# Second feed-forward block: rows handled in batches of four tiles, products in three rounded-and-residual terms

**Profile.** The page is one execution under the profiler, slowest core; times in us unless marked ns, Lnnn a source line. Parts: engine busy times, 40 slices in busy tenths (PEclk is TensorE's granted clock), DMA queues, the critical chain, the costliest instruction groups (busy, mean ns, idle before and its releaser), DMA issues. The chain is left out here.

```text
span 3713.6 us, 50037 instructions
## 1 busy us (share of the span) xinstructions
PE 3120.2 (84%) x14297; PEld 2402.3 (65%) x14329; DVE 2092.0 (56%) x5097; ACT 1850.3 (50%) x4896; POOL 1185.2 (32%) x3421
## 2 busy tenths in 40 slices
PE   7737775777777767777999998999999999999977
PEld 5426665666666656664444444888888888888743
DVE  3369888988888879867311112444343343434445
ACT  3499997899999979931100102232323222232211
POOL 1187775677777757710000000101001010010100
PEclk9855555555555555556999999999999999999988
DMA  5600000000000000002000000000000000000000
GB/s 169 185 26 18 18 26 10 18 18 26 18 18 18 18 18 18 1 33 95 23 0 0 0 0 34 18 28 11 17 11 17 28 11 17 11 17 12 1 30 28
DMA packets 84914, 99.04 MB, mean 27 GB/s; under 512 B 4932, under 2 KB 62664, under 8 KB 82144
## 3 DMA queue, kind: packets, MB, share of 16 engines
q1 hardware_dynamic: 84708, 97.11, 8.1%
HBM read 67.73 MB, written 29.36 MB: 26 GB/s over the span
## 5 line engine op out<-in xcount | busy, mean ns | idle before, releaser
L932 ACT ACTIVATE a_junk_act<-a_exps,a_thr 128x256 bf16<-128x256 f32 (+2 forms) x1536 | 922.8, 613 | 1.1 <-POOL a_thr L879 1.1
L683 PEld LDWEIGHTS a_ps_o<-v_all,a_pT 128*128 128x128 f32 x2560 | 573.4, 333 | 14.4 <-ACT x_all L953 7.6
L683 PE MATMUL a_ps_o<-v_all,a_pT 128*128 (+1 forms) x2560 | 561.5, 366 | 11.4 <-ACT a_pT L945 11.4
L1550 POOL TENSOR_TENSOR a_probs<-a_probs,a_rinv 128x1024 f32<-128x1024 f32 x64 | 121.5, 1899 | 1117.7 <-DVE a_rinv L1576 1117.7
L642 PE MATMUL a_ps_s<-a_kT,a_qT 64*128 64x384 f32 (+3 forms) x512 | 146.1, 617 | 372.1 <-ACT a_exps L914 359.1
L642 PEld LDWEIGHTS a_ps_s<-a_kT,a_qT 64*128 64x128 f32 x512 | 69.3, 296 | 430.0 <-ACT a_exps L914 399.6
L1373 PE MATMUL a_ps_p<-a_xT_high,a_w_low 128*128 128x512 f32 (+1 forms) x768 | 316.7, 412 | 6.9 <-DVE a_w_low L1561 6.9
L1489 ACT ACTIVATE a_probs<-a_probs 128x1024 f32<-128x1024 f32 x64 | 67.9, 1061 | 497.6 <-DVE a_probs L1569 497.6
L932 ACT ACTIVATION_READ_ACCUMULATOR a_junk_act<-a_exps,a_thr 128x1 f32 x1536 | 306.4, 200 | 0.0
L1602 DVE TENSOR_TENSOR x_all<-a_ps_y,x_all 128x512 f32<-128x512 f32 (+1 forms) x128 | 88.6, 692 | 379.9 <-PE a_ps_y L1455 379.9
L1376 PE MATMUL a_ps_p<-a_xT_high,a_w_high 128*128 128x512 f32 (+1 forms) x768 | 301.2, 392 | 0.0
(11 more groups left out here) (217 smaller groups left out, 6308.8 us busy)
## 6 DMA issues: line engine op xcount, KB each, us to landing
qT_scratch<-p_turned SPq DMA_DIRECT2D x32, 512.0 KB, 3.5
a_qT<-qT_scratch SPq DMA_DIRECT2D x64, 256.0 KB, 2.7
a_loaded<-in_w1T SPq DMA_DIRECT2D x8, 1536.0 KB, 6.3
kT_scratch<-p_turned SPq DMA_DIRECT2D x16, 512.0 KB, 4.7
a_kT<-kT_scratch SPq DMA_DIRECT2D x32, 256.0 KB, 3.6
a_loaded<-in_wo1T SPq DMA_DIRECT2D x8, 1024.0 KB, 4.8
xT_all<-in_qw_gu SPq DMA_DIRECT2D x4, 1376.0 KB, 5.9
p_xT<-in_xT SPq DMA_DIRECT2D x16, 256.0 KB, 2.7
```

The source lines that it names most:

```text
L683: last = nc.tensor.matmul(ps_o[:, col + j * HD0:col + (j + 1) * HD0], pT[:, bank, j * P:(j + 1) * P], v_all[:, i, kb, :], start=(x == 0 an ...
L932: last = nc.scalar.activation(junk_act[:, c, j, 0:L], exps[u][:, j, col:col + L], ACT.Sign, bias=thr[:, u, j:j + 1], scale=-1.0, accum_out ...
```

**Starting point.**

| what | value |
|---|---|
| time, median of 3 runs | 3714.6 us (3713.62 to 3716.12) |
| the profiled execution's own time | 3715.39 us |
| its span | 3713.6 us |
| granted TensorE clock, mean of the span | 0.776 |
| TensorE busy over the span | 3120.2 us (84%) |
| VectorE busy over the span | 2092.0 us (56%) |
| first weight load of this block issued | 3543.39 us after the span's start |
| last of the loads that open it landed | 3549.62 us |

**Task.**

```python
x = _layernorm(x + _L1_attn_ref(x, ...), axis=-1)
x = _layernorm(x + _L1_ffn_ref(x, ...), axis=-1)

def _L1_ffn_ref(x, W_up, gate_w, expert_bias, lora_A, lora_B):
    logits = x_flat @ gate_w.T + expert_bias          # 4 experts
    top1 = jnp.argmax(logits, axis=-1)
    one_hot = jax.nn.one_hot(top1, E, dtype=x_flat.dtype)
    base_out = jnp.einsum('bth,oh->bto', x, W_up)     # 512 x 512
    z = jnp.einsum('nh,erh->ner', x_flat, lora_A)     # 4 x rank 8
    d = jnp.einsum('ner,ehr->neh', z, lora_B) * SCALE
    delta = jnp.einsum('neh,ne->nh', d, one_hot)
    return base_out + delta.reshape(B, T, H)
```

**Modification.** The block runs by batches of four tiles, written out in full. The mean, the square root and the reciprocal of the first normalisation, the choice of the expert and the transposition of the coordinates are done once for four tiles. The weights and the transposed rows are split into a rounded fp32r part (ScalarE) and a residual (VectorE), and every fp32 product of rows with weights becomes three fp32r products: residual times rounded, rounded times residual, rounded times rounded. The gate and low-rank columns stand beside `W_up` in one tile. `ps_y` has three buffers and the output rows four. The expert's product stays in fp32. TensorE has an order of its own, in which the transposes and coordinates of the next batch stand between the products of this one. The core of the diff, without the removed lines (the functions that they make up are above):

```diff
+        w = m.sbuf("w", [P, KC, D + NZ])
+        w_high = m.sbuf("w_high", [P, KC, D + NZ], F32R)
+        w_low = m.sbuf("w_low", [P, KC, D + NZ], F32R)
+        wb = m.sbuf("wb", [P, D])
...
+        ps_y = m.psum("ps_y", [P, YB, D])
         ps_z = m.psum("ps_z", [P, 2, 512])
...
+        ps_zT = m.psum("ps_zT", [P, 512])
...
+            sp.dma_start(w[:, :, D:], a["wzT"].rearrange("(k p) n -> p k n", p=P)).then_inc(wz_in, 16)
+            sp.dma_start(bias[:], a["bias"].partition_broadcast(P)).then_inc(wz_in, 16)
+            sp.dma_start(w[:, :, 0:D], a["w_upT"].rearrange("(k p) n -> p k n", p=P)).then_inc(wz_in, 16)
+            for t in range(TT):
+                sp.dma_start(wb[t * E1 * RK:(t + 1) * E1 * RK, :], a["lora_BT"]).then_inc(w_in, 16)
...
             def turn(b, t):
...
+                n = b * TT + t
+                pe.wait_ge(normed, n + 1)
+                if n >= 2:
+                    pe.wait_ge(xT_out, n - 1)
+                for k in range(KC):
+                    last = nc.tensor.transpose(ps_n[:, n % 2, k * P:(k + 1) * P], x_view[:, b, t, k * P:(k + 1) * P], ident[:])
+                last.then_inc(turned, 1)
+            def terms(b, t, k, cols):
+                high, low = (x[:, b % 2, t, k * P:(k + 1) * P] for x in (xT_high, xT_low))
+                return (low, w_high[:, k, cols]), (high, w_low[:, k, cols]), (high, w_high[:, k, cols])
+            def coordinates(b, t):
+                if t == 0 and b >= 2:
+                    pe.wait_ge(z_out, b - 1)
+                pe.wait_ge(xT_out, b * TT + t + 1)
+                for k in range(KC):
+                    for x, (rows, weights) in enumerate(terms(b, t, k, slice(D, D + NZ))):
+                        last = nc.tensor.matmul(zw[:, b % 2, t, :], rows, weights, start=(t == 0 and k == 0 and x == 0),
+                                                stop=(k == KC - 1 and x == 2), skip_group_check=True)
+                if t == TT - 1:
+                    last.then_inc(z_done, 1)
+            def turn_z(b):
+                pe.wait_ge(z_out, b + 1)
+                if b >= 1:
+                    pe.wait_ge(zT_out, b)
+                nc.tensor.transpose(ps_zT[:, 0:P], z[:, b % 2, :, :, :].rearrange("p t e r -> p (t e r)"), ident[:])\
+                    .then_inc(z_turned, 1)
             def base(b, t):
...
+                n = b * TT + t
+                if n >= YB:
+                    pe.wait_ge(summed, n - YB + 1)
                 for k in range(KC):
...
+                    for x, (rows, weights) in enumerate(terms(b, t, k, slice(0, D))):
+                        nc.tensor.matmul(ps_y[:, n % YB, :], rows, weights, start=(k == 0 and x == 0), stop=False)
             def expert(b, t):
...
+                n = b * TT + t
+                rows = slice(t * E1 * RK, (t + 1) * E1 * RK)
+                pe.wait_ge(zT_out, b + 1)
+                nc.tensor.matmul(ps_y[:, n % YB, :], zT[rows, b % 2, :], wb[rows, :], start=False, stop=True)\
+                    .then_inc(y_done, 1)
+            for t in range(TT):
+                turn(0, t)
+            pe.wait_ge(w_split, 1)
+            for t in range(TT):
+                coordinates(0, t)
+            pe.wait_ge(w_in, 16 * TT)
+            for b in range(NB):
+                ahead = b + 1 < NB
+                base(b, 0)
+                turn_z(b)
+                base(b, 1)
+                expert(b, 0)
+                if ahead:
+                    turn(b + 1, 0)
+                    turn(b + 1, 1)
+                expert(b, 1)
+                base(b, 2)
+                if ahead:
+                    coordinates(b + 1, 0)
+                    coordinates(b + 1, 1)
+                    turn(b + 1, 2)
+                    turn(b + 1, 3)
+                expert(b, 2)
+                base(b, 3)
+                if ahead:
+                    coordinates(b + 1, 2)
+                    coordinates(b + 1, 3)
+                expert(b, 3)
         @block.scalar
         def _(act):
...
+            def root(b):
+                act.wait_ge(meaned, b + 1)
+                if b >= 2:
+                    act.wait_ge(inverted, b - 1)
+                nc.scalar.activation(sd[:, b % 2, :], mv[:, b % 2, :, 1], ACT.Sqrt, bias=eps[:, 0:1]).then_inc(rooted, 1)
             def rows_out(b, t):
...
+                n = b * TT + t
+                act.wait_ge(turned, n + 1)
+                if b >= 2:
+                    act.wait_ge(y_done, (b - 2) * TT + t + 1)
+                nc.scalar.activation(xT_high[:, b % 2, t, :], ps_n[:, n % 2, :], ACT.Copy).then_inc(xT_rounded, 1)
+            def coordinates_out(b):
+                act.wait_ge(z_turned, b + 1)
+                if b >= 2:
+                    act.wait_ge(y_done, (b - 1) * TT)
+                nc.scalar.activation(zT[:, b % 2, :], ps_zT[:, 0:P], ACT.Copy).then_inc(zT_out, 1)
+            def root2(n):
+                act.wait_ge(meaned2, n + 1)
+                nc.scalar.activation(sd2[:, n % YB, :], mv2[:, n % YB, 1:2], ACT.Sqrt, bias=eps[:, 0:1]).then_inc(rooted2, 1)
+            root(0)
+            act.wait_ge(wz_in, 48)
+            nc.scalar.activation(w_high[:], w[:], ACT.Copy).then_inc(w_rounded, 1)
+            for t in range(TT):
+                rows_out(0, t)
+            root(1)
+            for b in range(NB):
+                ahead = b + 1 < NB
+                coordinates_out(b)
+                for t in range(TT):
+                    if ahead and t < 2:
+                        rows_out(b + 1, t)
+                    root2(b * TT + t)
+                    if ahead and t == 1:
+                        rows_out(b + 1, 2)
+                        rows_out(b + 1, 3)
+                    if t == 3 and b + 2 < NB:
+                        root(b + 2)
...
+            def measure(b):
+                for t in range(TT):
+                    last = nc.vector.bn_stats(stats[:, t, :], x_view[:, b, t, :])
+                last.then_inc(stated, 1)
+                dve.wait_ge(stated, b + 1)
+                for t in range(TT):
+                    last = nc.vector.bn_aggr(mv[:, b % 2, t, :], stats[:, t, :])
+                last.then_inc(meaned, 1)
+            def normalise(b):
+                dve.wait_ge(rooted, b + 1)
+                nc.vector.reciprocal(rstd[:, b % 2, :], sd[:, b % 2, :]).then_inc(inverted, 1)
+                dve.wait_ge(inverted, b + 1)
+                for t in range(TT):
+                    nc.vector.tensor_scalar(x_view[:, b, t, :], x_view[:, b, t, :], mv[:, b % 2, t, 0:1],
+                                            rstd[:, b % 2, t:t + 1], ALU.subtract, ALU.mult).then_inc(normed, 1)
+            def low_part(b, t):
+                n = b * TT + t
+                dve.wait_ge(xT_rounded, n + 1)
+                if b >= 2:
+                    dve.wait_ge(y_done, (b - 2) * TT + t + 1)
+                nc.vector.tensor_tensor(xT_low[:, b % 2, t, :], ps_n[:, n % 2, :],
+                                        xT_high[:, b % 2, t, :].bitcast(F32), ALU.subtract).then_inc(xT_out, 1)
+            def choose(b):
                 done = [0]
                 def step(ins):
                     done[0] += 1
                     ins.then_inc(picked, 1)
...
+                    dve.wait_ge(picked, b * 6 + done[0])
+                dve.wait_ge(z_done, b + 1)
+                step(nc.vector.tensor_tensor(logit[:], zw[:, b % 2, :, 0:E1], bcast(bias[:], 1, TT), ALU.add))
+                step(nc.vector.tensor_reduce(best[:], logit[:], AX.X, ALU.max))
+                step(nc.vector.tensor_tensor(rank[:], logit[:], bcast(best[:], 2, E1), ALU.is_ge))
+                step(nc.vector.tensor_tensor(rank[:], rank[:], bcast(order[:], 1, TT), ALU.mult))
+                step(nc.vector.tensor_reduce(top[:], rank[:], AX.X, ALU.max))
+                step(nc.vector.tensor_tensor(chosen[:], rank[:], bcast(top[:], 2, E1), ALU.is_equal))
+                if b >= 2:
+                    dve.wait_ge(z_turned, b - 1)
+                nc.vector.tensor_tensor(z[:, b % 2, :, :, :],
+                                        zw[:, b % 2, :, E1:NZ].rearrange("p t (e r) -> p t e r", r=RK),
+                                        bcast(chosen[:], 3, RK), ALU.mult).then_inc(z_out, 1)
+            def add(n):
+                s = n % YB
+                dve.wait_ge(y_done, n + 1)
+                nc.vector.tensor_tensor(res[:, s, :], ps_y[:, s, :], x_view[:, n // TT, n % TT, :], ALU.add)\
+                    .then_inc(summed, 1)
+                dve.wait_ge(summed, n + 1)
+                nc.vector.bn_stats(stats2[:, s, :], res[:, s, :]).then_inc(stated2, 1)
+                dve.wait_ge(stated2, n + 1)
+                nc.vector.bn_aggr(mv2[:, s, :], stats2[:, s, :]).then_inc(meaned2, 1)
+            def finish(n):
+                s = n % YB
+                dve.wait_ge(rooted2, n + 1)
+                nc.vector.reciprocal(rstd2[:, s, :], sd2[:, s, :]).then_inc(inverted2, 1)
+                dve.wait_ge(inverted2, n + 1)
```

(136 more changed lines are left out.)

**Effect.** New time over old: 0.9900, so faster.

The changed kernel took 3678.18 us (median of 4 runs, 3671.19 to 3679.99) against 3714.11 us (4 runs): a ratio of 0.9900, 95% interval 0.9883 to 0.9917, 36 us less. The span of the profiled execution fell from 3713.6 to 3676.7 us.

A forecast was written before the change was run, and what follows sets the result against it. The block was taken as paced by TensorE and the VectorE chain it waits for. Start near 3562 us plus 104 us puts the last addition near 3666 instead of 3706.5, 40 us earlier: 3674 us, range 3662 to 3692.

The forecast's parts named there:

- the two reasons I gave: In the block: per-tile waits taken away, and three-term products quicker than fp32 ones; together the last addition 40 us earlier.
- Waits removed: In the block: per-tile waits for expert choice and its transposition go; one choice serves four tiles, hidden behind a product.
- Cheaper products: In the block: twelve W_up products per tile take 2.8 us instead of 3.68 or 5.92; narrow products allowed 1.5 us.
- The start: Ahead of the block: weight rounding, splitting and four tiles' coordinates move the first W_up product from 3553 to 3562 us.
- The pace: In the block: TensorE 5.9 us, VectorE 5.6, about 7 per tile; three batches of 28 us, last 20, total 104.
- The slower side: In the block: waits keep TensorE at half clock, 10.5 us per tile, kernel about 3722 us; chance of slower 0.02.

**Why the prediction was right, and which of its steps were wrong.**

I predicted 3674 us (3662 to 3692) and 3678.2 us was measured. The direction and the total were right, the accounting was not: of the two reasons I gave, only one gave the gain, and two errors of size cancelled, so that the sum came out so close was luck.

The main cause of the gain is the order by batches, with the choice made once for four tiles. With the order alone, and every product left in fp32, the kernel took 3660.9 us against 3716.6 us, 56 us less; with the three-term products alone, in the old order, it took 3728.1 us, 11.5 us more. Both parts together give 36 us.

**Waits removed: right.** The prediction said that the choice of an expert, made once for four tiles, would have a whole product to hide behind. TensorE waited 28.1 us in the middle of the block before, and not at all after. In the order alone with fp32 products it waits about 0.5 us for VectorE, and there its clock is 1.00 instead of 0.83, so behind the start the same W_up products of a tile take 3.4 to 3.6 us each time; before, one took 3.68 us and another 5.92 us. From the first W_up product to the last addition the order alone takes 92.6 us instead of 153.1, 60.5 us less. About 28 us of that are the waits. By busy time the W_up products, 128 records in both, cost 76.9 us before and 60.7 us there, so some 16 us come from the same products at a higher clock. Most of the rest is narrow products (20.9 to 11.2 us), transposes (14.0 to 7.8 us) and the expert's products (19.8 to 16.8 us); a part of the first two now stands ahead of the first W_up product, and the start is 5.1 us longer (17.6 instead of 12.4 us behind attention's last matmul). The prediction counted the waits, but not that the fp32 products would run at full clock in the new order.

**Cheaper products: wrong.** The prediction said that twelve fp32r products of 2.8 us instead of 3.68 to 5.92 us would quicken the block's pace. The 2.8 us was right (2.78 to 2.97 us at full clock), but as a saving it compared full clock with a mixture. Putting all products back into fp32 made the changed kernel 17 us faster. Where that goes can be read from the two traces. The first W_up product comes 27.4 us behind attention's last matmul instead of 17.6 us (3570.59 - 3543.18 and 3559.96 - 3542.39), which is 9.8 us, for splitting the weights and the rows and for 10.06 us of narrow products instead of 7.04. From there to the last addition it is 98.9 us instead of 92.6, another 6.3 us. At equal clock the three-term form would be cheaper: for one tile 2.97 + 1.30 us (24 narrow products, for two tiles, took 2.59) against 3.63 + 0.86 us (1.71 for two). But the clock is 0.83 with the one and 1.00 with the other. Most of the loss lies with the twelve narrow products: with these alone back in fp32 the kernel took 3663.3 us at clock 0.98, with the wide ones alone back in fp32 3681.1 us at 0.94. The wide ones in three terms, with the narrow ones in fp32, made the stretch behind the start 3.5 us shorter than no split at all (89.1 against 92.6 us) and the start 5.9 us longer.

**The start: mis-sized.** The prediction put the first W_up product near 3562 us; it came at 3570.6 us. 2.2 us of these 8.6 us is attention ending later in the profiled execution. The last weight load landed at 3553.32 us instead of 3549.62 us, 1.5 us later when counted from the end of attention. And the 48 narrow products ran at clock 0.50 and took 10.06 us; at the 2.59 us that 24 of them take at full clock it would be 5.2 us, so an estimated 4.9 us went there. Filling the idle time ahead of them did not help: with TensorE kept at work during the start the kernel took 3676.5 us, and the narrow products slowed from 0.11 to 0.21 us apart while they ran. A wait of 2.42 us right ahead of them was left in that run, so for the start alone it stays open whether that wait or the narrow products brought the fall.

**The pace: mis-sized the other way.** The prediction allowed 104 us from the first W_up product to the last addition, about 7 us a tile, with VectorE nearly as binding at 5.6 us. It was 98.9 us, 6.2 us a tile: VectorE was busy 45.83 of 80 us in the middle of the block, 57%, and no wait of TensorE for it is left. (The 6.3 us of VectorE per tile from which that 5.6 us was worked out was a slip: 25.11 us in 40 us, at 9.6 us a tile, is 6.0 us.) 8.6 us too late at the start and 5.1 us too fast behind it leave 3.5 us, the last addition at 3669.5 instead of 3666 us.

**The slower side: not met.** The prediction said that waits might keep TensorE at half clock, twelve products then cost 5.5 us, and the time be about 3722 us. TensorE had no waits left, yet between 3580 and 3660 us the clock was 0.83: the half clock came and went, and where it held, twelve wide products cost 5.4 us.

**What to carry to other kernels.**

When a change brings a new order and a new form of the arithmetic together, do each alone: here the order was worth 56 us and the form cost 17 of them. Weigh a three-term split for each product by itself. At full clock the 512-column products of a tile took 2.97 us in three terms and 3.63 us in fp32, and yet even the split of these alone lost 2.3 us of the whole (3663.3 against 3660.9 us), as the start grew by more than the rest shrank. For products of 36 columns the split makes twelve instructions of eight, 0.11 us apart at full clock in both forms, and here most blocks of them were followed by half clock for the wide products behind. Compare forms at the same granted clock first, then ask what clock each will get.

**What the runs showed of the hardware.**

- TensorE's clock fell with TensorE busy without a gap. In the changed kernel (windows, columns as above), first the 48 narrow products of the start; then a block of narrow products and the transposes behind it, the wide products, and narrow and wide ones again:

```profile
3560.00:3570.00 10.00, 10.00 (x50) 10.00 (x48) 4.14 (x10) 1.20 (x3) 0.00 (x0) 0.50 0.01 2
...
3584.40:3587.90 3.50, 3.50 (x33) 3.35 (x31) 1.51 (x4) 0.61 (x2) 0.00 (x0) 1.00 0.00 0
3587.90:3595.30 7.40, 7.40 (x19) 5.04 (x18) 6.71 (x17) 1.06 (x3) 0.00 (x0) 0.54 0.09 37
3595.30:3597.70 2.40, 2.40 (x23) 2.37 (x22) 0.00 (x0) 0.00 (x0) 0.00 (x0) 1.00 0.28 109
3597.70:3602.20 4.50, 4.50 (x11) 3.05 (x11) 3.11 (x11) 0.48 (x2) 0.00 (x0) 0.62 0.05 20
3602.20:3606.20 4.00, 4.00 (x19) 2.95 (x17) 2.30 (x7) 0.28 (x1) 0.00 (x0) 1.00 0.13 47
```

  From the second row on each fall comes behind narrow products, and each rise behind wide ones: the price is paid by the stretch that follows. The Trainium skill, "TensorE: Matmul & The Clock Gate", Part 1, "What's actually happening", says that a gate sets this clock by how busy the array has been of late. The first row agrees, with 0.50 soon behind a wait of TensorE of 7.4 us. The rows behind it show what the busy time of the records does not foretell: the clock fell to 0.54 while they had TensorE busy for 7.40 of 7.40 us.
- Busy time did not tell which kernel was better. Over 80 us TensorE was busy 80.00 us in the changed kernel and 79.48 us in the faster one with fp32 products. The Trainium skill, "Trainium Kernel Development and Optimization", Performance Expectations, calls matmul busy time "a bad metric" for how close a kernel is to roofline, because matmuls are pipelined. These two numbers fit the warning; here what the busy time hid was the clock, 0.83 against 1.00.
- Work added ahead of a stretch did not carry its clock through it: 13 added products held it at 1.00 from 3550 to 3560 us, and the 48 narrow ones that followed, 2.42 us behind, still took 9.34 us.
- With TensorE's work cheaper, VectorE showed: with the coordinates alone back in fp32 TensorE was busy 74.80 of 80 us, and between 3565 and 3655 us it waited 4.6 us for the choice of an expert, in two waits of up to 2.6 us.
